# Two attention phases of a four-layer graph network: the next pair's first scores moved ahead, score work in halves over two banks, more row work on GpSimd

### What is the reference?

```python
# layer 0 (scores is 12 heads x 128 x 128 for every graph)
scores = einsum('bhqd,bhkd->bhqk', q, k) / sqrt(32) + beta * adj
scores = where(adj > 0, scores, -9e15)
out = einsum('bhqk,bhkd->bhqd', softmax(scores), v)
# layer 2
scores = einsum('bqhd,bkhd->bhqk', q, k) * 384 ** -0.5 + (adj + adj)
out = einsum('bhqk,bkhd->bqhd', softmax(scores), v) @ Wo.T + bo
# after each layer
x = layernorm(x + out)
```

### Which lines change?

In both attention phases the scores of the next pair's first graph are computed inside the step of the present pair, between the two V projections, and the transposes of the second graph's probabilities come after them. The four score banks are one tensor of four banks; VectorE takes scores and maxima in halves (six heads, two banks) in place of quarters, and the transposed probabilities are copied out in halves too, one by ScalarE and one by VectorE for both graphs. GpSimd gets the mask, the residual addition of phase 0, the last quarter of the scaling in phase 3, and the normalisation of both graphs in one piece. The loads of x run three pairs ahead instead of two.

```diff
 # TensorE, one step
-                    if opening and main:
-                        transpose_rows(ph, i + 1, o, PROJ_BANKS, [[(v_ready, 2 * J - 1)], [(v_ready, 2 * J)]])
...
-                            weigh_values(I - 1, R0 - 2, o, 1)
-                        scores(I, s, 0, is_first(i))
...
+                    scores(I, s, 1, i)
                     if opening:
+                        opening_q(J, 0)
+                    if not is_first(i):
+                        mix_heads(I - 1, 1)
                     if opening:
+                        opening_q(J, 1)
+                    transpose_prob(I, 0, False)
+                    if opening:
+                        opening_k(J, 0)
+                        opening_k(J, 1)
+                    weigh_values(I, R0, s, 0, is_first(i))
                     if opening:
                         opening_v(J, 0)
+                        scores(J, o, 0, i + 1)
                         opening_v(J, 1)
+                    transpose_prob(I, 1, not opening)
+                    if opening and not (isinstance(i, int) and i == PAIRS - 2):
+                        opening_rows(i + 2, J + 1, s)
...
+                    mix_heads(I, 0)
+                    weigh_values(I, R0, s, 1, False)
 # VectorE
                     nc.vector.scalar_tensor_tensor(
-                        score[g][:, r], SCORE_BANKS[r][:, 0:D].rearrange("p (m q) -> p m q", m=C),
+                        score[g][:, rs, :, :].rearrange("p r m q -> p (r m) q"), score_psum[:, rs, 0:D],
...
-                def scale_last_half(i):
...
+                    if opening:
+                        opening_xT(J, 0)
+                        opening_xT(J, 1)
+                    if closing:
+                        unmix(i - 1, I - 1, o, 0)
+                    gate_rows(i, I, 0)
+                    take_scores(I, s, 1, 0)
+                    if closing:
+                        att_low(I - 1, 1)
+                    max_scores(I, 1, 0)
+                    take_scores(I, s, 1, 1)
+                    softmax_rcp(i, I, 0, 1)
+                    max_scores(I, 1, 1)
...
+                    att_low(I, 0)
                     if opening:
                         opening_v(J, o, 0)
+                        take_scores(J, o, 0, 0)
+                        max_scores(J, 0, 0)
+                        take_scores(J, o, 0, 1)
+                        max_scores(J, 0, 1)
                         opening_v(J, o, 1)
+                        softmax_rcp(i + 1, J, 0, 0)
+                    copy_probT_rest(I, 1)
 # GpSimd, one step
+                    scale_prob(i, I, 0, 0)
+                    scale_prob(i, I, 0, 1)
+                    if opening_next:
+                        opening(i + 1, J, o)
+                    add_bo(i, s)
+                    if closing:
+                        add_x(ph, i - 1, o)
+                    scale_prob(i, I, 1, 0)
+                    scale_prob(i, I, 1, 1)
+                    if closing:
+                        normalise(ph, i - 1)
```

More of the change, by code:

```diff
@@ L102, in build @@
         adj_in = [sb(f"adj_in{s}", [128, 2, N]) for s in range(2)]
-        y = [sb(f"y{g}", [128, D]) for g in range(2)]
+        y_pair = sb("y", [128, 2, D])
         y_stats = [sb(f"y_stats{g}", [128, 6]) for g in range(2)]
[L105 to L108, removed]
+        y_mv_pair = sb("y_mv", [128, 2, 2])
+        y_var_pair = sb("y_var", [128, 2])
+        y_rstd_pair = sb("y_rstd", [128, 2])
+        y_out_pair = sb("y_out", [128, 2, D])
+        y = [y_pair[:, g, :] for g in range(2)]
+        y_mv = [y_mv_pair[:, g, :] for g in range(2)]
+        y_var = [y_var_pair[:, g:g + 1] for g in range(2)]
+        y_rstd = [y_rstd_pair[:, g:g + 1] for g in range(2)]
+        y_out = [y_out_pair[:, g, :] for g in range(2)]
         xT_hi = sb("xT_hi", [128, C, G2], FP32R)
@@ L163, in build @@
         c_rs = [sb(f"c_rs{g}", [128, 3]) for g in range(2)]
-        bank = [ctx.enter_context(nc.psum_tensor(f"bank{n}", [128, 512], FP32)) for n in range(8)]
+        score_psum = ctx.enter_context(nc.psum_tensor("score_psum", [128, 4, 512], FP32))
+        bank = [score_psum[:, n, :] for n in range(4)]
+        bank += [ctx.enter_context(nc.psum_tensor(f"bank{n}", [128, 512], FP32)) for n in range(4, 8)]
         SCORE_BANKS = bank[0:4]
@@ L305, in _ @@
             load_x(PHASES[0], 1, 1)
+            load_adj(PHASES[0], 1, 1)
             for ph in PHASES:
+                ahead = 3 if ph["kind"] == "attention" else 2
                 if ph["r"] is not None:
                     load_res(ph, 0, 0)
+                if ahead == 3:
+                    load_x(ph, 2, 0)
                 def step(i, s):
[L311 to L315, removed]
+                    if not isinstance(i, int) or i + ahead < PAIRS:
+                        load_x(ph, i + ahead, (s + ahead) % 2)
+                    elif i + ahead - PAIRS < 2 and ph["p"] + 1 < len(PHASES):
+                        load_x(PHASES[ph["p"] + 1], i + ahead - PAIRS, (s + ahead) % 2)
+                    if not isinstance(i, int) or i + 2 < PAIRS:
+                        load_adj(ph, i + 2, s)
+                    elif ph["p"] + 1 < len(PHASES):
+                        load_adj(PHASES[ph["p"] + 1], i + 2 - PAIRS, s)
                     if is_first(i):
@@ L323, in step @@
                         load_res(ph, i + 1, 1 - s)
-                run_pairs(sp, step)
+                step(0, 0)
+                step(1, 1)
+                with sp.Fori(1, PAIRS // 2 - 2) as half:
+                    step(2 * half, 0)
+                    step(2 * half + 1, 1)
+                for i in range(PAIRS - 4, PAIRS):
+                    step(i, i % 2)
                 for g in range(2):
@@ L379, in wide, with opening_half, opening_q, opening_k @@
                     return last
[L381 to L387, removed]
+                def opening_half(weight, half, in_psum):
+                    for n, m in enumerate(((0, 1), (2,))[half]):
+                        last = wide(PROJ_BANKS[half][:, n * G2:(n + 1) * G2], weight, m)
+                    last.then_inc(in_psum, 1)
+                def opening_q(J, half):
+                    if half == 0:
+                        pe.wait_ge(xT_hi_ready, 2 * J + 2)
+                        pe.wait_ge(xT_lo_ready, 2 * J + 2)
+                    opening_half(0, half, q_in_psum)
+                def opening_k(J, half):
+                    pe.wait_ge(q_ready, 2 * J + half + 1)
+                    opening_half(1, half, k_in_psum)
                 def opening_v(J, g):
-                    hold(pe, k_ready, 2 * J + 1 + g)
+                    pe.wait_ge(k_ready, 2 * J + g + 1)
                     steps = [(a, b, c) for c in range(C) for a, b in (("hi", "hi"), ("hi", "lo"), ("lo", "hi"))]
@@ L395, in opening_v, with scores @@
                     last.then_inc(v_in_psum, 1)
-                def scores(I, s, g, first=False):
+                def scores(I, s, g, at):
                     n = 2 * I + g
[L401 to L404, removed]
+                    if g == 0:
+                        pe.wait_ge(k_ready, 2 * I + 2)
+                    if is_first(at) and g == 0:
+                        if before:
+                            pe.wait_ge(self_ready, 2 * PAIRS * (before["k"] + 1))
+                    elif is_first(at):
+                        pe.wait_ge(scores_ready, 2 * n)
+                    else:
+                        pe.wait_ge(probT_ready, n - 1)
+                        pe.wait_ge(probT_rest_ready, n - 1)
                     for m in range(C):
@@ L622, in opening_xT, with opening_q @@
                                          ACT.Copy).then_inc(xT_hi_ready, 1)
[L624 to L637, removed]
+                def opening_q(J, s, half):
+                    ms = ((0, 1), (2,))[half]
+                    act.wait_ge(q_in_psum, 2 * J + half + 1)
+                    if half == 0:
+                        hold(act, scores_in_psum, 2 * J - 2)
+                    if ph["masked"]:
+                        for x, m in enumerate(ms):
+                            last = nc.scalar.activation(qT[s][:, m, :], PROJ_BANKS[half][:, x * G2:(x + 1) * G2],
+                                                        ACT.Identity, bias=bq_col[:, m:m + 1])
+                    else:
+                        last = nc.scalar.activation(qT[s][:, ms[0]:ms[-1] + 1, :],
+                                                    PROJ_BANKS[half][:, 0:len(ms) * G2].rearrange("p (m q) -> p m q", q=G2),
+                                                    ACT.Copy)
+                    last.then_inc(q_ready, 1)
                 def opening_k(J, s, half):
@@ L888, in gate_rows @@
                     dve.wait_ge(abs_max_ready, at + 1)
-                    hold(dve, scale_ready, 3 * (i - 1) + 2 + g)
+                    hold(dve, scale_ready, 2 * at - 2)
                     nc.vector.tensor_scalar(p_gate[g][:, :], abs_max[g][:, :], 0.0, None, ALU.is_gt).then_inc(gate_ready, 1)
```

(71 more changed lines are left out.)

335 lines of the change are left out of this document (142 added, 193 removed).

### Where does the old version spend its time?

One profiled execution on the slowest core, in us unless ns is written; L12 is line 12 of the kernel. 1 busy time (PEld: TensorE's weight loads), 2 busy tenths in 40 slices (PEclk: granted clock), 3 DMA queues, 4 the chain that ended last, 5 costly groups with the idle time before them and its releaser, 6 DMA issues.

```text
span 2791.7 us, 73929 instructions
## 1 busy us (share of the span) xinstructions
PE 2633.5 (94%) x21504; PEld 2420.4 (87%) x21504; DVE 2479.8 (89%) x6384; ACT 1581.3 (57%) x5457; POOL 1247.4 (45%) x1931
## 2 busy tenths in 40 slices
PE   7999999989999999999999999999999989999998
PEld 6888888879999999888888888888888879888887
DVE  6888888897777778999999899899989989999999
ACT  5877877875444445333333477677766763333333
POOL 0000000005555555666666544444434446666665
PEclk9999999999999999999999999999999999999999
DMA  3222222123222113222222311121112112222222
GB/s 121 68 75 65 66 75 68 63 76 102 66 66 64 62 65 112 88 82 94 75 94 80 120 52 57 60 68 59 56 56 69 63 66 74 85 94 75 94 79 68
DMA packets 177939, 210.98 MB, mean 76 GB/s; under 512 B 13776, under 2 KB 177872, under 8 KB 177872
## 3 DMA queue, kind: packets, MB, share of 16 engines
q1 hardware_dynamic: 177872, 210.16, 23.6%
HBM read 147.20 MB, written 62.91 MB: 75 GB/s over the span
## 4 chain that ended last, share of the span: by engine, by line
PE 49%; DVE 21%; issue 16%; ACT 12%; DVEq 1%; POOL 0%; DMA 0%; ACTq 0%; SPq 0%; POOLq 0%
PE bank L547 21%; ACT prob L659 8%; PE bank L377 4%; PE bank L434 4%; PE bank L575 4%; PE bank L393 4%; DVE score L869 3%; PE bank L529 3%; DVE neg_max L877 2%; PE bank L468 2%; PE bank L342 2%; PE bank L565 2%; DVE prob L1058 1%; PE bank L566 1%; PE bank L452 1%
## 5 line engine op out<-in xcount | busy, mean ns | idle before, releaser
L659 ACT ACTIVATE prob<-score,neg_max 128x128 f32<-128x128 f32 x1536 | 597.2, 395 | 221.1 <-DVE neg_max L877 217.6
L547 PE MATMUL bank<-w_hi,xT_hi 128*128 128x384 f32 x1728 | 601.6, 348 | 0.7 <-issue 0.7
L547 PE MATMUL bank<-w_lo,xT_hi 128*128 128x384 f32 x1728 | 584.9, 339 | 0.0
L547 PE MATMUL bank<-w_hi,xT_lo 128*128 128x384 f32 x1728 | 584.7, 338 | 0.0
L1236 POOL TENSOR_TENSOR y_var<-y_mv,ln_eps 128x1 f32<-128x1 f32 x256 | 55.3, 216 | 825.3 <-DVE y_mv L813 818.1
L377 PE MATMUL bank<-xT_hi,w_hi 128*128 128x256 f32 x1152 | 334.6, 290 | 53.9 <-DVE xT_lo L830 39.1
L1333 POOL TENSOR_TENSOR side_lo<-score,side_hi 128x384 fp32r<-128x384 f32 x192 | 201.8, 1051 | 305.5 <-ACT side_hi L750 305.5
L547 PEld LDWEIGHTS bank<-w_hi,xT_hi 128*128 128x128 f32 x1728 | 324.4, 188 | 0.9 <-issue 0.9
L547 PEld LDWEIGHTS bank<-w_lo,xT_hi 128*128 128x128 f32 x1728 | 324.9, 188 | 0.0
L377 PE MATMUL bank<-xT_lo,w_hi 128*128 128x256 f32 x1152 | 324.5, 282 | 0.0
L377 PE MATMUL bank<-xT_hi,w_lo 128*128 128x256 f32 x1152 | 324.4, 282 | 0.0
(11 more groups left out here) (109 smaller groups left out, 6614.3 us busy)
## 6 DMA issues: line engine op xcount, KB each, us to landing
between<-y_out SPq DMA_DIRECT2D x256, 192.0 KB, 1.9
x_in<-between SPq DMA_DIRECT2D x128, 384.0 KB, 3.9
x_res<-between SPq DMA_DIRECT2D x96, 384.0 KB, 3.4
adj_in<-in_adj SPq DMA_DIRECT2D x160, 128.0 KB, 3.4
x_in<-in_x SPq DMA_DIRECT2D x32, 384.0 KB, 4.0
x_res<-in_x SPq DMA_DIRECT2D x32, 384.0 KB, 3.4
out_dram<-y_out SPq DMA_DIRECT2D x64, 192.0 KB, 1.9
w_raw<-in_L_gnn_Wq SPq DMA_DIRECT2D x2, 576.0 KB, 6.2
```

Of the source, the lines that this page charges most:

```text
L547: last = nc.tensor.matmul(dst, xT[a][:, c, g * N:(g + 1) * N], w[b][:, weight, c, :], start=x == 0, stop=x == len(steps) - 1)
L659: last = nc.scalar.activation(prob[g][:, r, m, :], score[g][:, r, m, :], ACT.Exp, bias=neg_max[g][:, hd:hd + 1], accum_out=p_sum[g][:, hd: ...
```

### How long did it take before?

| | before |
|---|---|
| median of 3 runs | 2793.24 us (2792.87 to 2793.99) |
| span of the profiled execution | 2791.7 us |
| TensorE busy | 2633.5 us, 94% |
| VectorE busy | 2479.8 us, 89% |
| ScalarE busy | 1581.3 us, 57% |
| GpSimd busy | 1247.4 us, 45% |
| chain that ended last, by engine | PE 49%, DVE 21%, issue 16%, ACT 12% |

### What was expected?

TensorE was taken to bound both attention phases, VectorE close behind. Gains of 0.4 and 0.5 us a pair, 32 times each, gave 13 + 16 us, less a little at the seams, about 26 us: 2767 us, range 2728 to 2803.

### What happened to the run time?

New time over old: 1.0026, so close to no change.

The changed kernel takes 2799.45 us against 2792.87 us in the same series of 16 runs each. The ratio is 1.0026 with a 95% interval of 1.0018 to 1.0034: slower, by about 7 us. The forecast was 2767 us.

What follows compares the result with a forecast made beforehand.

Steps and rivals of the forecast that it cites:

- the sum of the waits: Phase without a mask: TensorE's idle time set against new waits, leaving a pair about 0.4 us better.
- three new waits of 0.6, 0.8 and 0.3 us: TensorE waiting for VectorE's early takes and maximum, the second output projection for its low part, and GpSimd's scaling.
- TensorE's idle time is what can be won, 87 us.: Both attention phases: TensorE's work is unchanged, so at most its idle time, 7% and 6.5%, could be gained.
- The phase with a mask gets 0.5 us a pair better.: Masked phase: about 0.5 us gained a pair, 32 times, giving 16 us.
- A half saves 0.14 us over two quarters, 1.1 us a pair; VectorE gets 2 us lighter.: VectorE's takes and maxima: 547 ns a quarter against 958 ns for 768 elements; net 2 us, not itself on the path.
- 0.6 us for the score banks, 0.8 for the low part, 0.3 for GpSimd.: Losses a pair: second-half transposes after early scores; in the unmasked phase, the second graph's output projection and GpSimd's scaling.
- The strongest way to the other side: Unmasked phase: three waits plus semaphore delays exceed 1.4 us idle by 1 us a pair, ending at 2809 us; slower 0.18.
- GpSimd's load as a rival: Follow-up rival: GpSimd's new work slows VectorE; the prediction itself only allowed 0.3 us for GpSimd's scaling; no chance given.

### Why was the prediction wrong?

The step that failed is the sum of the waits: the prediction took TensorE's idle time of 1.4 us a pair in the phase without a mask, set three new waits of 0.6, 0.8 and 0.3 us against it, and read a gain of 0.4 us a pair, with VectorE's work off the path. Measured, a pair of that phase got 0.42 us longer.

The main cause of the measured outcome: the new order closes a chain through one nearly unbroken stretch of VectorE, 12.46 us from the early scores of the next pair to the reciprocal of its first graph (with ScalarE's first exponentials beside it, for which it waits 0.47 us), and with GpSimd's scaling (1.96 us) and TensorE's part (7.7 us) it makes 22.1 us a pair in the phase without a mask, where the old order took 21.7. Two runs show it from either side. With two small operations moved in that stretch, one ahead of the next take and one behind its end, and no work less, a pair fell from 22.11 to 21.56 us and the kernel from 2799 to 2785.28 us. With a reduction of 1.74 us a graph left out, a pair fell to 21.18 us and the kernel to 2772.52 us, while the same cut in the old order left a pair at 21.68 us (21.69 with the reduction).

- **"TensorE's idle time is what can be won, 87 us."** As a ceiling this was sound, but the idle time hardly changed: 1.29 us a pair before and 1.31 after in the phase without a mask. The 0.42 us came on top of TensorE's busy time (20.40 to 20.80 us), which counts the ends of matmuls in flight; two stops a pair became four. When the stretch was shortened, busy time fell again, to 20.47 us, with the same matmuls.
- **"The phase with a mask gets 0.5 us a pair better."** Mis-sized: it won 0.14 us. The wait for the score banks came as forecast (0.68 us for 0.6), but a wait of 0.25 us for the V addition and one of 0.09 for ScalarE's copy came with it. Idle time fell from 1.34 to 1.05 us a pair, and busy time rose by 0.15. The gain of the steady steps was lost again at the ends: the first three steps and the last took 4.8 us more.
- **"A half saves 0.14 us over two quarters, 1.1 us a pair; VectorE gets 2 us lighter."** Mis-sized: the durations of VectorE's operations overlap. Four takes and four maxima of a graph take 3.70 us in quarters and 3.70 us in halves. VectorE's busy time fell by 0.6 us a pair. Another part of the difference is a 12-element comparison that ran longer beside GpSimd: with GpSimd's bias addition moved away from it, busy time was 18.46 us, 1.3 less than before. The Trainium skill, "VectorE: DVE Perf Modes", section "The DRAIN you can't avoid", says that the next operation starts only when the pipeline is empty, but that one that isn't held starts earlier. The trace agrees with the second, with operations of 0.55 us that start 0.46 us apart.
- **Coarser pieces cost the next engine.** This term was missing. In the old order halves alone made the kernel 2824.83 us, and halved maxima alone 2844.62 us, since the first exponential of the second graph started 1.96 and 2.26 us behind its first take in place of 1.19. In the new order it no longer mattered: with quarters again the changed kernel took 2804.13 us against 2799.45, a pair 22.27 us against 22.11.
- **"0.6 us for the score banks, 0.8 for the low part, 0.3 for GpSimd."** The three stops came, with 0.68, 0.23 and 0.17 us, and a fourth for the V addition of 0.25 us. But the sum was done badly: 1.7 us of new stops in place of 1.4 of idle time is no gain, and the prediction took 0.4 us of gain from it. It also added stops up as if each stood alone. They don't: where the stops for score banks and V were taken away the kernel got slower (2827.52 us), because the work put off made VectorE wait 1.06 us for exponentials inside the stretch. What has a length is the closed chain, and the prediction never walked round one.
- **The strongest way to the other side** named in it, three waits that add up in the phase without a mask (2809 us), had the sign right, but not the mechanism: the three measured 1.08 us together, less than the idle time of before, and the phase got longer all the same, by 0.4 us a pair in place of 1.
- **GpSimd's load as a rival is out.** A 12-element comparison on VectorE took 628 ns in place of 173 beside GpSimd's bias addition. With the addition moved away it took 173 ns again, and a pair still 22.11 us. GpSimd's scaling is one link of the chain, with 1.96 us.

Not settled: whether the 18.85 us of the masked phase are set by the loop that its timeline shows (early scores, VectorE's takes, maxima and V addition, 5.50 us, then 13.28 us of TensorE), which no run tested alone; and how much of the 0.42 us each part of the change brings, since the cost of halves depends on the order.

### What carries over to other kernels?

When an order of work on several engines is changed, walk once round the loop: from one operation through what it releases on each engine, with the starts of operations queued in order, back to the same operation of the next step. That sum is the step; stops outside the loop only move when they are attacked, and an operation queued in the loop, though nobody needs it yet, delays all behind it (here two of 0.65 us together cost 0.55 us a step). Before merging operations, compare distances between starts, not mean durations, and ask when the first result reaches the next engine.

### What did the runs show of the hardware?

GpSimd can hold VectorE up. In phase 3 of the changed kernel GpSimd's addition ran from 1846.98 to 1848.81 us:

```profile
1846.98 1.83 POOL L1310 TENSOR_TENSOR x_res<-x_res,vec 128x768 f32<-128x768 f32 x1
```
```profile
1847.77 1.08 DVE L931 TENSOR_SCALAR p_gate<-abs_max 128x12 f32<-128x12 f32 x1
1848.76 0.18 DVE L944 RECIPROCAL p_rcp<-p_sum 128x6 f32<-128x6 f32 x1
```

VectorE's comparison of 12 elements, 0.17 us alone, ended at 1848.85, 0.04 us behind the addition's end. With the addition at another time all 53 comparisons took 172 to 175 ns. A take at 1863.52 kept its 0.96 us while GpSimd's scaling ran from 1863.92 on. The Trainium skill, "GPSIMD Engine Reference", section "Specifications", says that GpSimd shares its SBUF interfaces with VectorE and contends with instructions in a 2-port performance mode or with two SBUF inputs. That fits the comparison, which reads one SBUF tensor, only if it runs in such a mode; no run here shows the mode.

With the first maximum put off in both attention phases, TensorE's granted clock in 200 to 580 us was 0.96 on average, where it was 1.00 before and after; it stood idle for 0.89 and 1.08 us in each step there. The clock fell for a part of some steps to the lower of its two levels (1.2 in place of 2.4 GHz); behind the busy times stands the mean of the window, 0.57:

```profile
316.00:320.00 4.00, 3.79 (x53) 3.12 (x54) 2.02 (x4) 3.58 (x16) 0.00 (x0) 0.57 0.45 131
```

From 300 to 316 us the granted clock was 1.00. TensorE's stops of 0.89 and 1.08 us ended at 314.25 and 316.21 us, so the clock fell at about the end of the second. In the steady part of the phase each step in which the clock fell was 21.1 or 21.2 us long and each other one 19.6, so one such fall cost 1.5 us.
